# Sheaf phase of a graph network: three gather buffers, later scans, and message terms summed by TensorE

**Profiler page.** One profiled execution on the slowest core, in us unless ns is written; L12 is line 12 of the kernel. 1 busy time (PEld: TensorE's weight loads), 2 busy tenths in 40 slices (PEclk: granted clock), 3 DMA queues, 4 the chain that ended last, 5 costly groups with the idle time before them and its releaser, 6 DMA issues. The chain is left out here.

```text
span 4944.7 us, 54333 instructions
## 1 busy us (share of the span) xinstructions
PE 2709.2 (55%) x16582; PEld 1871.7 (38%) x16582; DVE 3214.9 (65%) x4727; ACT 1274.2 (26%) x1892; POOL 1995.8 (40%) x1835
## 2 busy tenths in 40 slices
PE   1056565556534777797996993233343333331476
PEld 1044344434312445465564661222222222221355
DVE  9476666766433788565564653676777676675796
ACT  0011111111102677253452550011111001110484
POOL 4577777777740121000000002766566666662000
PEclk9966666666656899898998995565555555555698
DMA  5166566655512886342341420344334433341242
GB/s 172 36 149 157 150 151 151 153 147 147 125 25 96 313 327 256 117 157 88 135 155 67 157 103 17 63 89 97 78 78 95 90 79 79 80 95 40 92 168 72
DMA packets 738055, 598.79 MB, mean 121 GB/s; under 512 B 486055, under 2 KB 676612, under 8 KB 714476
## 3 DMA queue, kind: packets, MB, share of 16 engines
q1 hardware_dynamic: 462650, 389.91, 26.8%
q0 software_dynamic: 64032, 141.68, 10.1%
q10 hardware_dynamic: 211282, 66.03, 5.7%
HBM read 396.80 MB, written 200.61 MB: 121 GB/s over the span
## 5 line engine op out<-in xcount | busy, mean ns | idle before, releaser
L1534 POOL DMA_INDIRECT sh_got_s<-sheaf_src,sh_st_src x800 | 893.0, 1116 | 482.6 <-issue 239.9
L486 POOL DMA_INDIRECT ms_got_s<-table_src,ms_st_src x800 | 848.9, 1061 | 336.2 <-issue 328.8
L1047 DVE CUSTOM_DVE_ANT_0 c_xs<-c_pa,c_logs 128x1024 f32<-128x1024 f32 (+1 forms) x400 | 379.0, 968 | 190.8 <-PE c_pa L1154 113.0
L126 POOL DMA_INDIRECT spread<-dst_tab,first_idx x25 | 24.3, 971 | 1130.1 <-DVEq L100 1122.8
L991 PE MATMUL c_pa<-c_esT,c_v 128*64 128x128 f32 (+1 forms) x5000 | 399.8, 286 | 85.7 <-DVE c_esT L1061 59.1
L973 PE MATMUL c_pa<-ident,c_xs 128*128 128x128 f32 x2500 | 369.5, 286 | 0.0
L1154 PE MATMUL c_pa<-c_kT,c_q_st 64*128 64x512 f32 (+1 forms) x800 | 341.3, 547 | 43.4 <-DVE c_peaks L1047 27.9
L991 PEld LDWEIGHTS c_pa<-c_esT,c_v 128*64 128x64 f32 (+1 forms) x5000 | 277.9, 138 | 224.1 <-issue 119.5
L1017 ACT ACTIVATE c_xs<-c_xs,c_neg 128x1536 f32<-128x1536 f32 x200 | 317.9, 1589 | 56.4 <-DVE c_neg L1056 56.0
L1157 PE MATMUL c_pa<-c_kT,c_q_st 64*128 64x512 f32 x600 | 323.7, 649 | 0.0
L614 PE MATMUL ms_pc<-ms_hot_l,ms_hot_x 128*125 128x256 bf16 (+1 forms) x1408 | 240.0, 342 | 150.4 <-DVE ms_hot_l L518 150.4
(11 more groups left out here) (369 smaller groups left out, 5851.2 us busy)
## 6 DMA issues: line engine op xcount, KB each, us to landing
c_logs<-logs SPq DMA_DIRECT2D x75, 1562.5 KB, 6.4
prefix<-ms_sums SPq DMA_DIRECT2D x44, 1792.0 KB
logs<-c_logs SPq DMA_DIRECT2D x25, 1562.5 KB, 7.0
at_logs<-logs SPq DMA_DIRECT2D x25, 1562.5 KB
runs<-ms_out_t ACTq DMA_DIRECT2D x200, 128.0 KB
sh_cont<-cont SPq DMA_DIRECT2D x100, 256.0 KB, 6.4
sums<-sh_out_t ACTq DMA_DIRECT2D x100, 256.0 KB
ms_seq<-in_dst_seq SPq DMA_DIRECT2D x200, 64.1 KB
```

The costliest lines, as they stand in the source:

```text
L486: pool.indirect_dma_start(got_s[u][:, i, q, :], None, dram["table_src"], bass.IndirectOffsetOnAxis(st_src[u][:, i, q:q + 1].bitcast(U32), ...
L1047: dve.tensor_tensor_reduce(xs[:, lo:lo + m], scores(b, lo, m), logs[:, lo:lo + m], 1.0, -3e38, ALU.add, ALU.max, self.peaks[:, b:b + 1]).t ...
L1534: pool.indirect_dma_start(got_s[u][:, 4 * i + k, :], None, dram["sheaf_src"], bass.IndirectOffsetOnAxis(st_src[u][:, i, k:k + 1].bitcast(U ...
```

**Timings so far.**

| | us |
|---|---|
| median of three executions | 4936.68 |
| lowest and highest | 4922.68, 5893.92 |
| the profiled execution | 4946.43 |
| its span | 4944.7 |
| PE busy | 2709.2 (55%) |
| DVE busy | 3214.9 (65%) |
| ACT busy | 1274.2 (26%) |
| POOL busy | 1995.8 (40%) |

**Computes.**

```python
Fve = _householder(_mlp(cat_ve, mlp1_w, mlp1_b, mlp2_w, mlp2_b))
Fue = _householder(_mlp(cat_ue, mlp1_w, mlp1_b, mlp2_w, mlp2_b))
msg = jnp.einsum('eka,ekb,ebh->eah', Fve, Fue, xjr)
msg = msg * (dis[col] * dis[row])[:, None, None]
agg = jax.ops.segment_sum(msg.reshape(-1, D * H), col, num_segments=n)
```

**Modification.** The gathered rows and the scans' mask rows get three buffers in place of two, so the loops now go through six blocks a turn. The scans of a block move into the middle of the next block's transports, and TensorE and ScalarE turn back and store the sums one block later. VectorE no longer adds the four products: each stays in a tile of its own, and TensorE, which turned the sum, now multiplies each with the identity and accumulates the four in PSUM. The matrix g is kept in the PSUM bank that later holds a turned piece.

```diff
+RING = 3
+TURN = 2 * RING
+assert HB % TURN == 1 and HB > TURN
...
-        got_s = [ph.sb(f"got_s{u}", [P, TB, WS]) for u in range(2)]
+        got_s = [ph.sb(f"got_s{r}", [P, TB, WS]) for r in range(RING)]
...
-        cont2 = [[ph.sb(f"cont2{g}_{u}", [P, SBLK]) for u in range(2)] for g in range(2)]
+        cont2 = [[ph.sb(f"cont2{g}_{r}", [P, SBLK]) for r in range(RING)] for g in range(2)]
...
-        g = ph.sb("g", [P, TB, 16])
-        msg = ph.sb("msg", [P, TB, F])
-        term = ph.sb("term", [P, TB, F])
+        terms = [ph.sb(f"term{k}", [P, TB, F]) for k in range(D4)]
...
+        g = pin[0][:, :].rearrange("p (t c) -> p t c", t=TB)
...
-            body(1, 1, 0)
-            with eng.Fori(0, HB // 2 - 1) as it:
-                body(it * 2 + 2, 0, it)
-                body(it * 2 + 3, 1, it + 1)
-            body(HB - 1, 0, HB // 2 - 1)
-            body(HB, 1, HB // 2)
+            body(1, 0)
+            with eng.Fori(0, HB // TURN - 1) as it:
+                for c in range(2, TURN + 2):
+                    body(c, it)
+            for c in range(2, TURN + 2):
+                body(c, HB // TURN - 1)
...
-            def load(b, at, u):
+            def load(b, at, c):
+                u, r = c % 2, c % RING
...
-                    sp.dma_start(cont2[k // 2][u][F * (k % 2):F * (k % 2) + F, :], of.to_broadcast([F, SBLK])).then_inc(seq_in[u], 16)
+                    sp.dma_start(cont2[k // 2][r][F * (k % 2):F * (k % 2) + F, :], of.to_broadcast([F, SBLK])).then_inc(seq_in[u], 16)
 
             load(0, 0, 1)
-            load(1, SBLK, 0)
-            at, done, masks = (sp.alloc_register(n) for n in ("sheaf_edges_at", "sheaf_blocks_done", "sheaf_masks_done"))
-            sp.reg_mov(at, SBLK)
-            sp.reg_mov(done, 0)
-            sp.reg_mov(masks, 0)
-
-            def again(u):
+            load(1, SBLK, 2)
+            sp.wait_ge(spread, 1)
+            sp.wait_ge(rows_turned, 1)
+            load(2, 2 * SBLK, 3)
+            at, done, pieces = (sp.alloc_register(n) for n in ("sheaf_edges_at", "sheaf_blocks_done", "sheaf_pieces_done"))
+            sp.reg_mov(at, 2 * SBLK)
+            sp.reg_mov(done, 1)
+            sp.reg_mov(pieces, 0)
+
+            def following(c):
                 sp.reg_add(at, at, SBLK)
                 sp.reg_add(done, done, 1)
-                sp.reg_add(masks, masks, 4)
-                n_done, n_masks = sp.snap(done), sp.snap(masks)
+                sp.reg_add(pieces, pieces, len(PIECES))
+                n_done, n_pieces = sp.snap(done), sp.snap(pieces)
                 sp.wait_ge(zero, 1)
-                sp.wait_ge(scanned, n_masks)
+                sp.wait_ge(scanned, n_pieces)
                 sp.wait_ge(spread, n_done)
                 sp.wait_ge(rows_turned, n_done)
-                load(n_done + 1, sp.snap(at), u)
-
-            with sp.Fori(0, (HB - 3) // 2):
-                again(1)
-                again(0)
-            again(1)
...
-            dve.sem_inc(messaged, 1)
+            dve.sem_inc(messaged, RING - 1)
...
+            def messages(n, r, s, between=lambda: None):
-                m4 = msg[:, :, :].rearrange("p t (a h) -> p t a h", a=4)
-                t4 = term[:, :, :].rearrange("p t (a h) -> p t a h", a=4)
                 for k in range(4):
                     b = ORDER[k]
-                    s.do(dve.tensor_tensor(
-                        t4 if k else m4,
-                        got_s[u][:, :, 2 * H16 + H16 * b:2 * H16 + H16 * (b + 1)].rearrange("p t (o h) -> p t o h", o=1)
+                    s.mark(dve.tensor_tensor(
+                        terms[k][:, :, :].rearrange("p t (a h) -> p t a h", a=4),
+                        got_s[r][:, :, 2 * H16 + H16 * b:2 * H16 + H16 * (b + 1)].rearrange("p t (o h) -> p t o h", o=1)
                         .to_broadcast([P, TB, 4, H16]), ga[:, :, :, k:k + 1].to_broadcast([P, TB, 4, H16]), ALU.mult))
-                    if k:
-                        s.do(dve.tensor_tensor(msg[:, :, :], msg[:, :, :], term[:, :, :], ALU.add))
+                dve.wait_ge(dv, s.base + s.n)
                 dve.sem_inc(messaged, 1)
...
-            s.do(dve.tensor_copy(keep["loops"][:, :, :], msg[:, 0:NC, :]))
-            along(1, 1, 0)
-
+            for k, to in enumerate((terms[0], terms[0], keep["loops"])):
+                s.do(dve.tensor_tensor(to[:, 0:NC, :], terms[0][:, 0:NC, :], terms[k + 1][:, 0:NC, :], ALU.add))
+            LOOPS = s.n - PER
+            along(1, 0)
+
+            def scans(c, it):
+                n, r = number(c, it), c % RING
+                for j, (k, h) in enumerate(PIECES):
+                    dve.wait_ge(turned, n * 4 + j - 3)
+                    dve.tensor_tensor_scan(run[k][h][:, :], cont2[k][r][:, 512 * h:512 * h + 512], pin[j % 2][:, :],
+                                           run[k][1 - h][:, 511:512], ALU.mult, ALU.add).then_inc(scanned, 1)
+                    dve.wait_ge(scanned, n * 4 + j - 3)
+
+            def body(c, it):
+                n, (r, turns) = number(c, it), ring(c, it)
+                dve.wait_ge(got[r], turns * 512 + 512)
                 if not is_block(n, HB - 1, HB):
-                    stage(n + 1, u)
+                    stage(n + 1, c % 2)
 
                 def between():
                     if not is_block(n, HB):
-                        along(n + 1, 1 - u, it + (1 - u))
-
-                s = Steps(dve, dv, n * PER + 1)
-                messages(n, u, s, between)
+                        along(c + 1, it)
+                    if not is_block(n, 1):
+                        scans(c - 1, it)
+
+                s = Steps(dve, dv, n * PER + LOOPS)
+                messages(n, r, s, between)
                 assert s.n == PER
-                for j, (k, h) in enumerate(PIECES):
-                    dve.wait_ge(turned, n * 4 + j - 3)
-                    dve.tensor_tensor_scan(run[k][h][:, :], cont2[k][u][:, 512 * h:512 * h + 512], pin[j % 2][:, :],
-                                           run[k][1 - h][:, 511:512], ALU.mult, ALU.add).then_inc(scanned, 1)
-                    dve.wait_ge(scanned, n * 4 + j - 3)
 
             loop(dve, body)
+            scans(TURN + 1, HB // TURN - 1)
...
-            def body(n, u, it):
-                if not is_block(n, HB):
-                    turn_rows(n + 1, 1 - u, it + (1 - u))
-                    hidden_and_entries(n + 1, 1 - u)
-                pe.wait_ge(messaged, n + 2)
-
-                def to_scan(j):
-                    k, h = PIECES[j]
-                    for i in range(4 * h, 4 * h + 4):
-                        ins = pe.transpose(pin[j % 2][:, P * (i % 4):P * (i % 4) + P],
-                                           msg[:, 4 * i + 2 * k:4 * i + 2 * k + 2, :].rearrange("p t f -> p (t f)"),
-                                           keep["ident"][:, :])
-                    ins.then_inc(turned, 1)
-
-                to_scan(0)
-                to_scan(1)
+            def to_scan(j):
+                k, h = PIECES[j]
+                for i in range(4 * h, 4 * h + 4):
+                    for b, term in enumerate(terms):
+                        ins = pe.matmul(pin[j % 2][:, P * (i % 4):P * (i % 4) + P],
+                                        term[:, 4 * i + 2 * k:4 * i + 2 * k + 2, :].rearrange("p t f -> p (t f)"),
+                                        keep["ident"][:, :], start=(b == 0), stop=(b == D4 - 1))
+                ins.then_inc(turned, 1)
+
+            def sums_back(n):
...
                     pe.wait_ge(scanned, n * 4 + j - 3)
                     if j + 2 < len(PIECES):
@@ -1720,7 +1740,20 @@
                         ins = pe.transpose(pout[:, P * i:P * i + P], run[k][h][:, P * i:P * i + P], keep["ident"][:, :])
                     ins.then_inc(backed, 1)
 
+            def body(c, it):
+                n = number(c, it)
+                if not is_block(n, HB):
+                    turn_rows(c + 1, it)
+                if not is_block(n, 1):
+                    sums_back(number(c - 1, it))
+                if not is_block(n, HB):
+                    hidden_and_entries(number(c + 1, it), (c + 1) % 2)
+                pe.wait_ge(messaged, n + RING)
+                to_scan(0)
+                to_scan(1)
+
             loop(pe, body)
+            sums_back(HB)
...
-            def body(n, u, it):
-                roots(n)
-                if not is_block(n, HB):
-                    sources(n + 1, 1 - u, it + (1 - u))
-                    hide(n + 1)
-                    entries_out(n + 1)
+            def sums_out(n):
...
+            def body(c, it):
+                n = number(c, it)
+                roots(n)
+                if not is_block(n, 1):
+                    sums_out(number(c - 1, it))
+                if not is_block(n, HB):
+                    sources(c + 1, it)
+                    hide(number(c + 1, it))
+                    entries_out(number(c + 1, it))
+
             loop(act, body)
+            sums_out(HB)
```

(115 more changed lines are left out.)

**Forecast.** VectorE's round of 45 to 47 us, just over GpSimd's floor, was to bound a block: from 56 to about 47 us, 25 x 9 = 225 us, less some 15 us: 4937 - 210 = 4727 us; predicted 4725, range 4650 to 4860.

**After the run.** Run time went down by 4.9%.

The changed kernel takes 4687.54 us (median of four runs, 4678.78 to 4689.85), and the ratio to the kernel before is 0.9506, 95% interval 0.9475 to 0.9536: 4.9% faster. Of the four runs of the kernel before that stood beside it, two (5045.63 and 5893.92 us) were disturbed and are left out of the ratio. The profiled executions took 4946.43 us before and 4687.18 us after, 259.2 us less.

The account below looks back on a forecast made before the run.

Parts of the forecast that it names:

- GpSimd's wait for buffers: Gathers of the 25 blocks: 226.0 us in 12 waits for buffers the messages have not released; three buffers take this away.
- GpSimd's floor: Gathers of a block: without the wait they occupy GpSimd 44.5 us, perhaps somewhat less, as three additions that slow gathers go.
- VectorE's round and TensorE's clock: VectorE's block round: 54 us in TensorE's slow clock, 40 in the fast; at about 0.75 to 0.8, 45 to 47 us.
- The three additions off VectorE: Summing the products: VectorE loses 6.9 us a block; TensorE rises from 20 to 46 us (slow clock) or about 25 (fast).
- The later scans: Scans moved into the next block: they find their messages turned and their mask rows loaded; no separate size given.
- The tail: End of the sheaf phase: the last block's scans now come after everything and cost some 15 us.
- The way to the other side: TensorE stays at the slow clock: round 56 to 58 us, longer tail, about 4970 us; no chance of its own given.

**Why the prediction was right, and where its sizes were off.**

The forecast was 4725 us, between 4650 and 4860 us, and faster by over 2% with a chance of 0.85. Measured were 4687.54 us, 0.9506 of the time before (0.9475 to 0.9536). The direction and the order of size held, and the gain was 249 us (from 4936.68 us) instead of 210. In what follows, a block's round is the average time from one block's scans to the next block's, and GpSimd's own time is how long the 32 gathers of a block occupy it, with the 0.305 us between two.

**Main cause.** The gathers of the source rows no longer wait for the messages, because they have a third buffer. With two buffers GpSimd stood 226.0 us in 12 waits until VectorE had used a buffer, and in the changed kernel no such wait is left. With the third buffer added alone, the loads of the other rows as late as before, the kernel took 4802.46 us, 0.9724 of before. With all of the change but gathers only two blocks ahead it took 4802.15 us, 0.9725. So the buffer gives 2.8% when it is added first, and 2.2% of the time before is lost when it is taken away from the whole. Taken away so, it is the largest of the parts: g in PSUM is worth 0.8%, the later scans 1.0%, the sums on TensorE nothing. The earlier loads of the destination and mask rows give 1.65% alone (0.9835), and nothing once the third buffer is there (0.9730 with them, 0.9724 without). The later scans, g in PSUM and the sums on TensorE were not added to the kernel before one by one.

**What brought the rest.** With the third buffer and the earlier loads alone, GpSimd's own time for a block's 32 gathers was 49.0 us and the round of a block 48.9 us: 0.9730 of before. With g in PSUM and the sums on TensorE besides, its own time fell to 41.4 us, and the time to 0.9605; the limit was then VectorE's round of 47.0 us. The scans in the middle of the next block took it from there to 0.9506. They shorten VectorE's wait for the four turned pieces of a block's messages from 352.1 to 188.4 us, and give back 89 us in a wait for the entries, the outputs of the small network (8.2 to 97.1 us).

**GpSimd's wait for buffers (right).** The prediction read 44.5 us of occupation in a block of 56 us, with the remainder as a wait that a third buffer removes. The wait went. The 56 us were read from two blocks; over all 24 rounds the mean was 54.7 us.

**GpSimd's floor (mis-sized, and no further off by luck).** The prediction kept 44.5 us as the floor, "perhaps somewhat less", and counted only the three additions that go. The floor came out at 41.0 us. Two terms of opposite sign are missing. The 44.5 us were read in a kernel in which GpSimd still stood in every second block until the messages were done, so that fewer gathers met VectorE's large instructions; with the third buffer added alone they met them in every block, and its own time was 48.1 us. That the two terms partly cancel is luck. The other term is g in PSUM. A gather beside a product took 0.94 us with g in PSUM and 1.89 to 2.45 us with g in SBUF, all else equal; putting g back took the kernel to 4729.3 us, 0.9582, and made GpSimd the limit at 45.6 us a block. The Trainium skill, page SBUF — State Buffer, section "Who interferes with whom", says that a VectorE instruction with two SBUF inputs contends with a GpSimd instruction that reads SBUF, and one with at most one SBUF input, outside the 2-port performance modes, does not. By that rule four products a block stop holding the gathers up; the trace agrees, 0.94 us beside them.

**VectorE's round and TensorE's clock (mis-sized by 1 to 3 us).** The prediction made VectorE's round 45 to 47 us at a granted TensorE clock of 0.75 to 0.8: 32 us of work, and 13 to 15 us in which TensorE's turning is in its way. The clock was 0.81 and the round 44.1 us: 31.4 us of work (557.79 us of 784), 7.5 us of waits for turned pieces (188.4 us in 25 blocks), 3.9 us for the entries (97.1 us), which the prediction had at nothing, and about 1.3 us of shorter waits. That it was VectorE's round, and not GpSimd's, that set the time was right: GpSimd had 3 us to spare.

**The three additions off VectorE (right that TensorE pays; what it is worth was left open).** The prediction counted 6.9 us a block off VectorE and 11 to 26 us more on TensorE, by its clock, half of it in VectorE's way. Its sum did not say what remains of that: nothing. With VectorE adding again and all else as changed, the kernel took 4695.17 us, 0.9509, beside 0.9506. VectorE's waits for turned pieces fell from 188.4 to 6.6 us in that run, which paid for the additions, and the granted clock of TensorE was 0.60 instead of 0.81 and did not matter. The limit was GpSimd's own time there, 44.7 us, as its gathers met the three additions.

**The later scans (direction right).** The prediction said that they find their messages turned. Only the first two of the four pieces are: the other two are still turned between the scans, and VectorE waits for each. Where VectorE adds and TensorE has 16 instructions a block to turn with instead of 128, these waits were 6.6 us in all. With the scans put back right behind the messages the kernel took 4745.16 us, 0.9605.

**The tail (there, and smaller; another reason).** The prediction took off 15 us, since the last block's scans now come after everything. They did before too. What is longer is the wait for TensorE ahead of them, as VectorE's last instructions for the messages and its first scans behind them show, first before, then after:

```profile
4518.98 2.29 DVE L1630 TENSOR_TENSOR sh_msg<-sh_msg,sh_term 128x2048 f32<-128x2048 f32 x1
...
4522.54 3.91 DVE L1655 TENSOR_TENSOR_SCAN sh_run<-sh_cont,sh_run,sh_pin 128x512 f32<-128x512 f32 x3 [1.27 <-PE sh_pin L1707]
```

```profile
4242.84 8.88 DVE L1642 TENSOR_TENSOR sh_term<-sh_got_s,sh_pin 128x2048 f32<-128x2048 f32 x4
...
4257.44 1.28 DVE L1663 TENSOR_TENSOR_SCAN sh_run<-sh_cont,sh_run,sh_pin 128x512 f32<-128x512 f32 x1 [5.72 <-PE sh_pin L1728]
```

The messages are done at 4251.7 us instead of 4521.3 us, 269.6 us sooner where the prediction had 225. From there to the end of the program it was 423.4 us before and is 433.7 us now: the tail costs 10.3 us, and 259.3 us are left.

**The way to the other side.** TensorE at the slow clock all through, with a round of 56 to 58 us, did not come about: the granted clock was 0.81, and TensorE was 68% busy. No run held TensorE at the slow clock with all this work, so what the clock is worth here was not measured.

**What stays open.** The entries reach VectorE late in the changed kernel, and ScalarE's issues of four stores stand ahead of its reading of the gathered rows: it waits 107.2 us for "issue" before that in 784 us. That this causes the 97.1 us is argued from the trace. With the scans right behind their messages the wait was 8.2 us, but there TensorE's turning back and the scans had moved together with the stores; the stores were not moved alone.

**What to carry to other kernels.**

Reckon a ring of buffers by the two floors beside it: the gathering engine's own time and the round of the engine that uses the rows. Here the third buffer lowered the round to the higher of the two (GpSimd's 48 to 49 us) and no further, and from there each further part of the change was worth only what it took from that one: moving 6.9 us of additions to another engine was worth nothing (0.9506 and 0.9509). Take the gathering engine's time per transfer from stretches with the neighbour's instructions that will be there, since where their operands lie changes it (41.0 and 45.6 us a block), and not from stretches in which it stands still while they run (45.0 us before, 48.1 us once it no longer did).

**What the runs showed of the hardware.**

- A GpSimd indirect transfer of 128 rows took 0.94 us alone or beside a VectorE product of 128x2048 with one operand in PSUM, and 1.9 to 3.06 us beside one with both in SBUF. Beside smaller VectorE instructions with both operands in SBUF (128x512 and 128x1024) it took 1.0 to 1.9 us. Over a block, four such products cost 4.6 us, three such additions 3.7 us, and all seven 7.1 and 8.0 us in two runs: 1.0 to 1.2 us each.
- The product itself, of 128x2048, took 2.28 us with its second operand in PSUM, and 2.28 us with it in SBUF.
- Granted clock of TensorE in the stretch of the sheaf phase: 0.58 where it was 37% busy, 0.60 at 41%, and 0.81 at 68%. Sixteen instructions of 128x128 take 3.78 us at the lower of the two levels (1.2 GHz), and 32 take 3.74 us at the higher (2.4 GHz):

```profile
3796.46 3.74 PE L1728 MATMUL sh_pin<-ident,sh_term 128*128 128x128 f32 x32
...
3811.49 3.78 PE L1708 MATMUL sh_pz<-ident,sh_zin 128*128 128x128 f32 x16 [6.34 <-ACT sh_zin L1769]
```
